# Queries centred by one matmul on a transposed x, with the copies and the merge in another order

## The edit

The host also hands over x transposed. One matmul by I - 1/D centres the queries in place of norm and transpose, and the scores are then unscaled by the deviation, which goes into the exponential as its scale, with the row maximum times the same factor as its bias. The merge weights of groups 1 to 5 are made on ScalarE by four activations in place of one VectorE operation. The order of the loads, of the prologue and of the loop changes on ScalarE and TensorE.

```diff
 @block.sync
+            load_in("qt", 0)          # qt: x_t, x transposed on the host, 2 MB in four loads
             load_x(0)
-            load_x(1)
             load_in("ct", 0)
             sp.dma_start(wm_wr_sb[:, :], wm_wr).then_inc(small_in, 16)
+            load_in("qt", 1)
+            load_x(1)
...
 @block.gpsimd
+            nc.gpsimd.memset(center[:, :], -1.0 / D)    # affine_select then puts 1 - 1/D on the diagonal
...
+            rstd_q(1)
             rstd_q(2)
-            rstd_q(3)
             mask_bias(2)
             mask_bias(3)
             first_indirect()
+            rstd_q(3)
             mask_bias(4)
             mask_bias(5)
             rstd_q(4)
-            mask_bias(6)
-            mask_bias(7)
-            rstd_q(5)
             for g in range(NG):
                 scatter(g)
+                if g < 3:
+                    rstd_q(5 + g)
                 if g < 2:
-                    rstd_q(6 + g)
+                    mask_bias(6 + g)
 @block.scalar
-            def norm_q(g, js=range(G)):    # qn = xs * r1 + nmr1, an activation a batch
...
             def softmax_exp(g):
-                sc.wait_ge(max_up, g + 1)
+                sc.wait_ge(shift_up, g + 1)
...
                     last = nc.scalar.activation(prob[:, g % 2, js], s_ps[g % 2][:, js], ACT.Exp,
-                                                bias=nmax[:, g % 2, j:j + 1],
+                                                bias=shift[:, g % 2, j:j + 1], scale=r1[:, G * g + j:G * g + j + 1],
                                                 accum_out=rsum[:, g % 2, j:j + 1])
+            def merge_weights(g):
+                sc.wait_ge(rinv_up, g + 1)
+                if g >= 2:
+                    sc.wait_ge(mixed, g - 1)
+                for j in range(G):
+                    js = slice(S * j, S * j + S)
+                    last = nc.scalar.activation(wms[:, g % 2, js], wmg[:, :], ACT.Copy, scale=rinv[:, g % 2, j:j + 1])
+                last.then_inc(merge_w, 1)
...
             q_copy(0)
             sc.wait_ge(gates_in, 16)
             nc.scalar.activation(exp_2g[:, :], gates, ACT.Exp, scale=2.0).then_inc(exp_2g_up, 1)
-            rstd_first(1)
-            norm_q(1, range(0, G // 2))
+            sc.wait_ge(ident_up, 3)
+            rstd_first()
+            q_copy(1)
             softmax_exp(0)
-            q_copy(1)
             mix_copy(0)
-            norm_q(2, range(0, G // 2))
+            q_copy(2)
             softmax_exp(1)
-            norm_q(2, range(G // 2, G))
-            q_copy(2)
+            merge_weights(1)
             for i in range(2, NG + 2):
-                if i == 2:
-                    x1_copy(0)
-                    mix_copy(1)
-                if i + 1 < NG:
-                    norm_q(i + 1, range(0, G // 2))
-                if 2 < i:
-                    x1_copy(i - 2)
-                if i + 1 < NG:
-                    norm_q(i + 1, range(G // 2, G))
-                rstd_h(i - 2)
-                if 2 < i < NG + 1:
-                    mix_copy(i - 1)
+                x1_copy(i - 2)
+                if i < NG + 1:
+                    mix_copy(i - 1)
+                rstd_h(i - 2)
+                if i + 1 < NG:
+                    q_copy(i + 1)
                 if i < NG:
                     softmax_exp(i)
-                if i + 1 < NG:
-                    q_copy(i + 1)
+                if i in ACT_WEIGHTS:          # (1, 2, 3, 4, 5)
+                    merge_weights(i)
                 route_exp(i - 2)
 @block.vector
-            def shift_q(g):        # nmr1 = -mean * r1
-            def norm_half(g):      # half of the norms of groups 0 and 1
+            def shift_scores(g):
...
+                dve.wait_ge(max_up, g + 1)
+                nc.vector.tensor_tensor(shift[:, g % 2, :], nmax[:, g % 2, :], r1[:, G * g:G * g + G],
+                                        ALU.mult).then_inc(shift_up, 1)
...
             for i in range(2, NG + 2):
                 if i < NG:
                     row_max(i)
+                    shift_scores(i)
...
-                if i < NG:
+                if i < NG and i not in ACT_WEIGHTS:
                     merge_weights(i)
                 if i + 2 < NG:
-                    shift_q(i + 2)
-                if i + 3 < NG:
-                    stats_q(i + 3)
-                    aggregate_q(i + 3)
+                    stats_q(i + 2)
+                    aggregate_q(i + 2)
 @block.tensor
-            def turn_q(g):         # four transposes of qn
+            def center_q(g):
...
+                nc.tensor.matmul(q_ps[:, :], center[:, :], xt_in[:, G * g:G * g + G, :], start=True,
+                                 stop=True).then_inc(q_centered, 1)
...
-            busy(h_ps, 5)
-            turn_q(1)
+            center_q(1)
             masks(1)
-            busy(h_ps, 3)
+            busy(h_ps, 6)
+            scores(1)
             mix(0)
-            scores(1)
+            center_q(2)
+            busy(h_ps, 1)
             merge(0)
-            busy(h_ps, 1)
-            turn_x1(0)
-            busy(s_ps[0], 2)
-            turn_q(2)
-            mix(1)
             masks(2)
             scores(2)
+            turn_x1(0)
             for i in range(2, NG + 3):
                 if i == GA + 2:
                     counts(i - 3)
-                if 2 < i < NG + 1:
+                if i < NG + 1:
                     mix(i - 1)
                 if i < NG + 2:
                     logits(i - 2)
-                if i + 1 < NG:
-                    turn_q(i + 1)
                 if i < NG + 1:
                     merge(i - 1)
+                if i + 1 < NG:
+                    center_q(i + 1)
```

More of the change, by code:

```diff
@@ L51 @@
 LOADS = [(0, 1), (1, 2), (2, 4), (4, 8)]
+ACT_WEIGHTS = (1, 2, 3, 4, 5)
 XLOADS = [(0, 1), (1, 2), (2, 4), (4, 6), (6, 8)]
@@ L61, with build @@
 U8 = mybir.dt.uint8
-def build(nc, x, ctx_n, ctx_t, mask, gates_b, wm_wr, w_1, w_2, b_2, out):
+def build(nc, x, x_t, ctx_n, ctx_t, mask, gates_b, wm_wr, w_1, w_2, b_2, out):
     with ExitStack() as stack:
@@ L79, in build @@
         xs = sb("xs", [P, B, D])
+        xt_in = sb("xt_in", [P, B, S])
         cn = sb("cn", [P, B, D])
@@ L92, in build @@
         ident = sb("ident", [P, P])
+        center = sb("center", [P, P])
         ident_b = sb("ident_b", [P, P], BF16)
@@ L122, in build @@
         r1 = sb("r1", [P, B])
-        nmr1 = sb("nmr1", [P, B])
         slot = sb("slot", [P, B], I32)
         st1 = sb("st1", [P, 2, G, 6])
-        qn = sb("qn", [P, 2, G * D])
         qt = sb("qt", [P, 2, G * S])
         nmax = sb("nmax", [P, 2, G])
+        shift = sb("shift", [P, 2, G])
         prob = sb("prob", [P, 2, G * S])
@@ L215, in build @@
         x_in = [sem(f"x_in{i}") for i in range(len(XLOADS))]
+        qt_in = [sem(f"qt_in{i}") for i in range(len(LOADS))]
         ct_in = [sem(f"ct_in{i}") for i in range(len(LOADS))]
@@ L223, in build @@
         pool_const = sem("pool_const")
+        ones_up = sem("ones_up")
         ident_up = sem("ident_up")
@@ L237, in build @@
         rstd1 = sem("rstd1")
-        shift1 = sem("shift1")
-        normed0 = sem("normed0")
-        normed1 = sem("normed1")
         mask_up = sem("mask_up")
-        q_turned = sem("q_turned")
+        q_centered = sem("q_centered")
         q_up = sem("q_up")
@@ L245, in build @@
         max_up = sem("max_up")
+        shift_up = sem("shift_up")
         exp_up = sem("exp_up")
@@ L311, in load_in @@
                 bs = slice(LOADS[i][0] * G, LOADS[i][1] * G)
-                dst, src, done = {"mask": (mk, mask, mk_in), "ct": (ct, ctx_t, ct_in), "cn": (cn, ctx_n, cn_in)}[what]
+                dst, src, done = {"mask": (mk, mask, mk_in), "qt": (xt_in, x_t, qt_in), "ct": (ct, ctx_t, ct_in), "cn": (cn, ctx_n, cn_in)}[what]
                 sp.dma_start(dst[:, bs, :], src[:, bs, :]).then_inc(done[i], 16)
@@ L317, in load_x @@
                 sp.dma_start(xs[:, bs, :], x[:, bs, :]).then_inc(x_in[i], 16)
+            load_in("qt", 0)
             load_x(0)
-            load_x(1)
             load_in("ct", 0)
             sp.dma_start(wm_wr_sb[:, :], wm_wr).then_inc(small_in, 16)
+            load_in("qt", 1)
+            load_x(1)
+            for what, i in [("cn", 0), ("ct", 1), ("qt", 2)]:
+                load_in(what, i)
             load_x(2)
-            load_in("cn", 0)
-            load_in("ct", 1)
+            for what, i in [("cn", 1), ("mask", 2), ("ct", 2), ("cn", 2), ("qt", 3)]:
+                load_in(what, i)
             load_x(3)
-            for what, i in [("cn", 1), ("mask", 2), ("ct", 2), ("cn", 2)]:
-                load_in(what, i)
+            load_in("mask", 3)
+            load_in("ct", 3)
             load_x(4)
-            for what, i in [("mask", 3), ("ct", 3), ("cn", 3)]:
-                load_in(what, i)
+            load_in("cn", 3)
             sp.dma_start(w1[:, :, :], w_1).then_inc(w_in, 16)
@@ L364, in _ @@
         def _(pool):
-            nc.gpsimd.memset(ident[:, :], 0.0)
```

(69 more changed lines are left out.)

## The computation

```python
x = x + tanh(g_xattn) * xattn(ctx, ctx, layernorm(x), mask, W_merge, b_merge)
x = x + tanh(g_ffn)   * ffn(layernorm(x), Wr, W1, b1, W2, b2)

def xattn(v, k, q, mask, W_merge, b_merge):        # 32 batches, 128 x 128 each
    scores = einsum('bqd,bkd->bqk', q, k) / sqrt(128)
    att = softmax(where(mask, -1e9, scores))       # over k
    atted = swapaxes(einsum('bqk,bkd->bqd', att, v), -1, -2)
    return einsum('bdl,ol->bdo', atted, W_merge) + b_merge

def ffn(h, Wr, W1, b1, W2, b2):                    # 4096 tokens, 8 experts
    probs = softmax(h @ Wr); e = argmax(probs)     # one expert a token
    return max(probs) * (gelu(h @ W1[e] + b1[e]) @ W2[e] + b2[e])
```

## Where the time went without the edit

| | before |
|---|---|
| median time | 151.29 us |
| profiled execution | 151.26 us |
| its span | 149.4 us |
| PE busy | 129.0 us (86%) |
| DVE busy | 119.1 us (80%) |
| ACT busy | 110.1 us (74%) |
| POOL busy | 92.2 us (62%) |
| first load of a tile of the second stage | issued at 66.24 us |
| granted clock of TensorE, 0 to 62 us | 1.00 |
| granted clock, 62 to 66 / 66 to 70 / 70 to 74 us | 0.61 / 0.50 / 0.61 |

### One profiled run, no edit

One profiled execution on the slowest core, in us unless ns is written; L12 is line 12 of the kernel. 1 busy time (PEld: TensorE's weight loads), 2 busy tenths in 40 slices (PEclk: granted clock), 3 DMA queues, 4 the chain that ended last, 5 costly groups with the idle time before them and its releaser, 6 DMA issues. The chain is left out here.

```text
span 149.4 us, 4109 instructions
## 1 busy us (share of the span) xinstructions
PE 129.0 (86%) x1080; PEld 118.7 (79%) x1085; DVE 119.1 (80%) x549; ACT 110.1 (74%) x381; POOL 92.2 (62%) x126
## 2 busy tenths in 40 slices
PE   0998799979879889515999999999999999999991
PEld 0365587878869877414999999999999999999980
DVE  0579878999998889969998999888788788788620
ACT  3364877989789574344688888888888888888760
POOL 7348883388787777776822785555555555555563
PEclk9999999999999999955799999999999999999998
DMA  4899999997111111115431332222222222200010
GB/s 120 187 411 402 421 440 431 424 371 170 58 41 37 58 56 55 60 55 124 114 80 54 77 92 87 74 57 76 68 62 68 68 72 65 73 35 18 35 32 0
DMA packets 12150, 19.54 MB, mean 131 GB/s; under 512 B 2241, under 2 KB 8900, under 8 KB 11616
## 3 DMA queue, kind: packets, MB, share of 16 engines
q1 hardware_dynamic: 9392, 14.72, 29.4%
q0 software_dynamic: 2304, 4.37, 8.6%
q10 hardware_dynamic: 432, 0.20, 0.7%
HBM read 14.36 MB, written 5.37 MB: 132 GB/s over the span
## 5 line engine op out<-in xcount | busy, mean ns | idle before, releaser
L475 POOL DMA_INDIRECT out<-ob,oidx x39 | 39.5, 1013 | 33.4 <-DVE ob L913 31.6
L616 ACT ACTIVATE act<-bank,w1s 128x128 f32<-128x128 f32 x156 | 44.5, 369 | 10.5 <-PE bank L1200 10.3
L1200 PE MATMUL bank<-htt,w1s 128*128 128x128 f32 x312 | 42.7, 281 | 0.0
L1213 PE MATMUL bank<-w2s,act 128*128 128x128 f32 x312 | 41.3, 275 | 0.3 <-ACT act L616 0.3
L1200 PEld LDWEIGHTS bank<-htt,w1s 128*128 128x128 f32 x312 | 39.3, 198 | 0.3 <-ACT htt L607 0.3
L433 POOL DMA_INDIRECT table<-rows,slot x32 | 32.4, 1012 | 11.0 <-issue 10.2
L1213 PEld LDWEIGHTS bank<-w2s,act 128*128 128x128 f32 x312 | 38.0, 192 | 0.5 <-ACT act L616 0.5
L895 DVE COPY w1s<-w 128x516 f32 x39 | 18.1, 465 | 9.6 <-ACT act L616 8.3
L600 ACT ACTIVATE hln<-hx 128x128 f32<-128x128 f32 x39 | 19.7, 507 | 1.7 <-DMA hx<-table 1.7
L899 DVE COPY w2s<-w 128x512 f32 x39 | 19.1, 489 | 0.0
L913 DVE SCALAR_TENSOR_TENSOR ob<-bank,gp,xz 128x128 f32<-128x128 f32 x39 | 13.2, 339 | 4.2 <-PE bank L1213 4.2
(11 more groups left out here) (142 smaller groups left out, 203.2 us busy)
## 6 DMA issues: line engine op xcount, KB each, us to landing
hx<-table SPq DMA_DIRECT2D x39, 67.0 KB, 2.1
w<-in_w SPq DMA_DIRECT2D x1, 2064.0 KB, 18.4
w<-in_w SPq DMA_DIRECT2D x1, 2048.0 KB, 22.6
xs<-in_x SPq DMA_DIRECT2D x3, 512.0 KB, 7.3
ct<-in_ctx_t SPq DMA_DIRECT2D x1, 1024.0 KB, 11.3
cn<-in_ctx_n SPq DMA_DIRECT2D x1, 1024.0 KB, 13.8
out<-ob,oidx POOLq DMA_INDIRECT x39, 2.3
table<-zrow SPq DMA_DIRECT2D x1, 536.0 KB, 27.3
```

Of the source, the lines that this page charges most:

```text
L475: nc.gpsimd.indirect_dma_start(out=out, out_offset=bass.IndirectOffsetOnAxis(ap=oidx[u][:, 0:1].bitcast(U32), axis=0), in_=ob[u][:, :], in ...
L616: last = nc.scalar.activation(act[u][:, cs], up_ps[u][:, cs], ACT.Gelu, bias=w1s[u][:, F + c:F + c + 1])
L1200: last = nc.tensor.matmul(up_ps[u][:, cs], w1s[u][:, cs], htt[u][:, :], start=True, stop=True)
L1213: last = nc.tensor.matmul(dn_ps[u][:, 0:D], act[u][:, cs], w2s[s % STEP][:, cs], start=(c == 0), stop=(c == FC - 1))
```

## Timing with the edit

Slower: a run takes 7.3% more time than it did.

The changed kernel takes 162.8 us (median of four runs, 162.56 to 163.12) against 151.65 us for the kernel before in the same comparison. The ratio is 1.0734, with a 95% interval of 1.0688 to 1.0781. Ratios leave out executions in the chip's slower state, two of the ten of the kernel that took 150.27 us.

A forecast was written before the change was run, and what follows sets the result against it. VectorE bounded the old first-stage loop (6.3 us an iteration), a serial ring (8.4 us) the new: 151.3 + 10.5 for five rings - 2 for prologue and last two iterations = 159.8 us, range 155.5 to 165.

The forecast's parts named there:

- The bound: First-stage loop: VectorE bounds it at 6.3 us an iteration; by VectorE alone the change would bring about 5.7 us.
- The length of the ring: First-stage loop: exponentials, weights, mix, logits, merge, centring and copy run serially, 8.4 us against 6.3 an iteration.
- the stretch from the start of the mix to the end of the centring: TensorE, first-stage loop: mix about 1.0 us, logits 0.9, bias 0.3, merge 1.0, centring about 1.0.
- The clock: TensorE, first-stage loop: longer pauses could lower its granted clock and stretch the loop further; no size given.
- the forecast of 42 us for the five steps: First-stage loop, group 1's exponentials to group 6's: 42 us where the old trace has 31.5.
- The prologue: Before the first-stage loop: gives back about 0.5 us.
- The last iterations: Last two iterations of the first-stage loop: VectorE work partly hidden now, gives back about 1.5 us.
- The second stage: After the first-stage loop: PE-bound, it only starts later or earlier with the first stage.
- The other side: First-stage loop: serial chain far shorter, VectorE still bounding at 5.7 us, time 147.3 us; faster by over 0.5%: chance 0.08.
- the relief of VectorE: First-stage loop: merge weights leave VectorE, about 0.6 us an iteration; five iterations and the prologue could gain about 4 us.

## Looking back

### Why the prediction came out right, and which of its terms missed

**The main cause.** The change put the copy of the centred queries of group i+1 ahead of the exponentials of group i on ScalarE, and the centring itself behind the mix and merge of group i-1 on TensorE. The mix (the product of probabilities and merge weights) waits for weights made from the previous exponentials. So the loop became one chain through three engines, in which each member waits for the one before. The five steps from group 1's exponentials to group 6's took 43.5 us where they had taken 31.5, and the kernel 162.8 us for 151.65. With the copy put back behind the exponentials alone, and all the rest of the change kept, the kernel took 150.27 us, against 151.15 us for the kernel before in the same set of runs. With the centring put ahead of the mix alone, it took 151.59 us. With the same two orders put into the old kernel, and nothing else, it took 161.9 us for 151.03: a ring through partly other members (norms and VectorE's weights in place of ScalarE's weights and the mix), with steps of 8.16 us at full clock.

**The bound.** The prediction said that VectorE bounded the old loop at 6.3 us a group and that this would stop to matter. Before, VectorE was busy for 5.90 of the 6.30 us of a step, which fits; no run isolated it. That it stopped to matter is shown: in the new loop VectorE waits over 2 us a step for the exponentials, and with the weights given back to VectorE the kernel took 157.82 us, less than the 162.8 us of the whole change.

**The length of the ring.** It was summed as 8.4 us and measures 7.91 us at full clock. Term by term, from the step that starts at 23.88 us: exponentials 1.9 for 1.5, hand-over and inverse 0.2 for 0.4, weights 1.3 for 1.5, the stretch from the start of the mix to the end of the centring 3.9 for 4.2, copy to the next exponential 0.5 for 0.6, other hand-overs 0.1 for 0.2. The exponentials were undercounted because the old rows were taken for them: one of them takes 461 ns with the deviation as its scale, and took 366 ns without. The Trainium skill's page "ScalarE: Activation LUTs", section "What ACT_TABLE_LOAD costs", says that each per-partition pointer operand adds about 93 ns to an activation. This trace agrees: the scale became such an operand, and the difference is 95 ns.

**The clock.** The prediction's sum had no term for it; it was named only as a risk. It was worth 4.0 us in the loop: two of the five steps took 9.54 and 10.25 us, where the granted clock averaged 0.82 and 0.73 of full. The pause before the mix was then filled with six matmuls whose result nothing uses. In the execution that was traced the clock stayed at 1.00 through the loop, the steps took 7.90 or 7.91 us, and the second stage began 3.9 us earlier; the kernel took 160.53 us. That shows the clock as the cause of the two long steps. The gain in total time is less sharply measured: the two kernels were timed in different sets of runs, and their ratios to the kernel before, 1.0734 (1.0688 to 1.0781) and 1.0599 (1.051 to 1.0689), just touch. The Trainium skill's page "TensorE: Matmul & The Clock Gate", section "What's actually happening", says that the throttled clock is the default and that activity releases it. The traces agree: the same ring with matmuls in its pause kept the full clock. So it is in part luck that the forecast of 42 us for the five steps came near the measured 43.5: 2.5 us too much for the ring and 4.0 us too little for the clock partly cancel.

**The ends.** The prologue was to give back 0.5 us and gave 0.6: group 1's exponentials start at 15.98 us for 16.57. The last iterations were to give back 1.5 us and gave nothing. From group 6's exponentials to the first load of the second stage both kernels take 18.1 us. The term assumed that hidden work of VectorE would shorten the tail. The step from group 6 to group 7 took 5.45 us for 5.29, and from group 7 on 12.7 us for 12.9. The second stage, forecast as unchanged, took 0.5 us more from its first load to the end (83.7 for 83.2). The sum of 159.8 us is 3 us short of the 162.8 measured: the clock, the tail and the second stage make it short, the ring's length takes part of that back.

**The other side.** The prediction's strongest way to a gain was that the ring would be far shorter than summed. It is not. With the copy put back behind the exponentials, so without the ring, the rest of the change is worth a little: 150.27 us for 151.15, a ratio of 0.9917 (0.9884 to 0.995). That is less than the 4 us that the relief of VectorE was priced at: the five steps take 30.2 us for 31.5, about 6.0 us each, where 5.7 had been reckoned. What bounds them then is not shown. In the step of that kernel from 33.66 to 39.69 us VectorE is busy for 5.73 of 6.03 us and has no wait of 0.2 us or more; ScalarE is busy for 5.24 us and waits 0.77 us for TensorE.

### What to carry to other kernels

Before an operation is moved ahead of another in a software pipeline, follow the waits of every engine once round the loop: if each member waits for the one before and the last is the first of the next turn, the sum of their durations is the step, however idle each engine looks. Two moves that are harmless apart can close such a ring together, and undoing either opens it again. Work should leave an engine only if that engine bounds the loop after the change, and a ring costs twice where TensorE's clock also falls in it (here five steps took 12.0 us longer than before, 4.0 us of them by the clock).

### What was not expected of the hardware

The granted clock fell in a loop in which TensorE never paused for longer than 1.7 us before the mix, and it did so irregularly: in two of five like steps of the changed kernel. The pause before the mix alone does not sort the runs. With the weights made on VectorE it was 1.06 us once and 0.71 to 0.73 us after that, and with the pause filled 0.34 us; in neither trace did the clock fall in the loop. In the old kernel with the two orders it was 0.69 us at most, with one of 0.83 us before the merge, and the clock fell twice, to 0.50 from about 40 to 43 us and again from about 57 us. TensorE was busy there for 6.01 of 8.16 us in the step from 24.73 us, in the changed kernel for 5.71 of 7.91, with the weights on VectorE for 5.84 of 7.32. What decides it is open.

The time won inside the loop did not all arrive at the end. In the traced execution with the pauses filled 3.9 us were won by the first load of the second stage and 3.1 us were left in the span (158.2 for 161.3 us), with more of the second stage's start at half clock. That the clock there is the cause was not tested.
